# Attention probabilities turned by VectorE and moved to their key partitions through a DRAM scratch, instead of transposed by TensorE

### Which function is being tuned?

```python
mod = (_silu(L0_c) @ L0_wmod).reshape(L0_c.shape[0], 6, 1, -1)
sa, ca, ga, sb, cb, gb = (mod[:, 0], mod[:, 1], mod[:, 2], mod[:, 3], mod[:, 4], mod[:, 5])
h = _layernorm(x, axis=-1) * (1 + ca) + sa
# attention, per batch and head
k, q, v = (jnp.einsum('ihd,bpd->biph', W, h) for W in (W_K, W_Q, W_V))
scores = jnp.einsum('biph,biqh->biqp', k, q)
attn = jax.nn.softmax(masked / jnp.sqrt(jnp.float32(d_head)), axis=-1)   # causal
z = jnp.einsum('biqp,biph->biqh', attn, v)
out = jnp.einsum('df,bqf->bqd', W_O, z_flat)
x = x + ga * out
h = _layernorm(x, axis=-1) * (1 + cb) + sb
x = x + gb * ffn(h)      # 2 shared experts, 6 routed ones, hidden width 256 each
```

### What does the change do?

The probabilities no longer pass TensorE. VectorE turns each 32x32 block of a tile by its own transpose into `turned`; the SP queue stores a group of four tiles (2 MB for the upper one, 1 MB for the lower) to a DRAM scratch by one transfer, waits for it, and loads it by four transfers, each to 32 key partitions. ScalarE makes the hi part and GpSimd the lo part, both from SBUF. The values product of a unit moves to the next slot, its lower outputs to the one after. The values are projected untransposed for two heads at once, every second slot; even slots carry this work. GpSimd multiplies the output weights by ga, both batches are normalised before the first unit, and the second batch's are kept in DRAM, so that the units of both batches follow each other. The first expert steps are mixed with the end of attention, and the residual enters the feed-forward sum at its start, divided by gb, where it was added at the end. The diff, cut to its core (`T` is `turn`, `M` is `row_max`):

```diff
+    p_dram = [nc.dram_tensor(f"p_scratch{g}", (P, 4, 4 * (g + 1) * P), F32, kind="Internal").ap() for g in range(2)]
...
+    P_PARTS = [[(j, 1, j) for j in range(4)],
+               [(0, 2, 0), (2, 2, 0)] + [(4 + j, 1, j) for j in range(4)]]
...
+        turned = [sb(f"turned{g}", [P, 4, 4 * (g + 1), 4, Q4], F32, attn) for g in range(NG)]
+        probs = sb("probs", [P, 2 * S], F32, attn)
...
+        def probs_tile(i):
+            return probs[:, P_AT[i]:P_AT[i] + P * (i + 1)]
...
+        def p_part(pT, g, part):
+            j, n, t = part
+            return pT[g][:, :, j:j + n, t:4, :].rearrange("p r j t i -> p r (j t i)") if t == 0 else \
+                pT[g][:, :, j, t:4, :].rearrange("p r t i -> p r (t i)")
...
+            def move_probs(U, g):
+                sp.wait_ge(turn_done, QT * U + (QT if g == 0 else TPG))
+                sp.dma_start(p_dram[g], turned[g][:, :, :, :, :].rearrange("p c j t i -> p c (j t i)")) \
+                  .then_inc(p_stored[g], 16)
+                sp.wait_ge(p_stored[g], 16 * U + 16)
+                blocks = p_dram[g].rearrange("(r p) c f -> c p r f", r=4)
+                for col in range(4):
+                    sp.dma_start(pT_lo[g][Q4 * col:Q4 * (col + 1)].bitcast(F32).rearrange("p r j t i -> p r (j t i)"),
+                                 blocks[col]).then_inc(p_moved[g], 16)
...
+            def slot(U, head=None, wo_head=None, pair=None):
+                if head is not None:
+                    load_qk(U + 2, head)
+                if wo_head is not None:
+                    load_wo(U, wo_head)
+                move_probs(U, 1)
+                move_probs(U, 0)
+                if pair is not None:
+                    load_wv(*pair)
...
+            def split_probs(U, g):
+                for k, part in enumerate(P_PARTS[g]):
+                    pool.wait_ge(p_hi_done, NPP * U + (0 if g else len(P_PARTS[1])) + k + 1)
+                    nc.gpsimd.tensor_tensor(p_part(pT_lo, g, part), p_part(pT_lo, g, part).bitcast(F32),
+                                            p_part(pT_hi, g, part).bitcast(F32), ALU.subtract).then_inc(p_lo_done, 1)
...
+            def slot(U, par, b=0, b_wo=None, pair=None):
+                split_qk(U + 1, first_of(U - 1, 1 - par) + PROJ[Q0] + 1)
+                split_wo(U - 1, b if b_wo is None else b_wo, first_of(U, par) + OUT_LOW + 4)
+                if pair is not None:
+                    split_wv(pair)
+                split_probs(U, 1)
+                split_probs(U, 0)
...
-            def p_round(unit, i, part=slice(None)):
-                for k in GROUPS_OF[i][part]:
-                    _, j, n = P_GROUPS[k]
-                    act.wait_ge(pT_done, NPG * unit + k + 1)
-                    nc_act.activation(p_block(pT_hi, i, j, n), p_bank(k, n), ACT.Copy).then_inc(p_hi_done, 1)
...
+            def p_round(U, g):
+                act.wait_ge(p_moved[g], MOVES * U + MOVES)
+                for part in P_PARTS[g]:
+                    nc_act.activation(p_part(pT_hi, g, part), p_part(pT_lo, g, part).bitcast(F32), ACT.Copy) \
+                          .then_inc(p_hi_done, 1)
...
+                softmax_exp(U, par, 7)
+                softmax_exp(U, par, 6)
+                softmax_exp(U, par, 5)
+                softmax_exp(U, par, 4)
+                z_round(at + PV_HIGH, 1, bank_of(par, PV_HIGH))
+                softmax_exp(U, par, 3)
+                softmax_exp(U, par, 2)
+                z_round(at + PV_LOW, 0, bank_of(par, PV_LOW))
+                softmax_exp(U, par, 1)
+                softmax_exp(U, par, 0)
+                if not has_next:
+                    return
+                proj(K0)
+                proj(K1)
+                proj(Q1)
+                p_round(U, 1)
+                proj(Q0)
                 p_round(U, 0)
...
-            def p_rest(unit, i, part=slice(None)):
-                for k in GROUPS_OF[i][part]:
-                    _, j, n = P_GROUPS[k]
-                    dve.wait_ge(p_hi_done, NPG * unit + k + 1)
-                    v.tensor_tensor(p_block(pT_lo, i, j, n), p_bank(k, n), p_block(pT_hi, i, j, n).bitcast(F32),
-                                    ALU.subtract).then_inc(p_lo_done, 1)
...
+            def turn(U, i, first=False):
+                g = i // TPG
+                dve.wait_ge(exp_done, QT * U + QT - i)
+                if first:
+                    dve.wait_ge(turned_zeroed, NG)
+                elif i % TPG == TPG - 1:
+                    dve.wait_ge(p_moved[g], MOVES * U)
+                v.transpose(turned[g][:, :, 0:i + 1, i % TPG, :].rearrange("p c j i -> p j c i"),
+                            probs_tile(i).rearrange("p (j c k) -> p j c k", c=4, k=Q4)).then_inc(turn_done, 1)
...
+                M(7)
+                M(6)
+                T(7)
+                for t in range(TPG):
+                    low(t)
+                low_ready()
+                T(6)
+                M(5)
+                M(4)
+                T(5)
+                z_rest(U - 1, 1 - par, halves, 1, bank_of(par, PV_HIGH))
+                M(3)
+                M(2)
+                T(4)
+                z_rest(U - 1, 1 - par, halves + 1, 0, bank_of(par, PV_LOW))
+                M(1)
+                M(0)
+                T(3)
...
+                high(0, OUT_HIGH[0])
+                proj(K0)
+                T(2)
+                high(1, OUT_HIGH[1])
+                proj(K1)
+                T(1)
+                T(0)
...
-            def p_transpose(unit, i, used, part=slice(None)):
-                pe.wait_ge(exp_done, QT * unit + i + 1)
-                for k in GROUPS_OF[i][part]:
-                    _, j0, n = P_GROUPS[k]
-                    used(k)
-                    for j in range(n):
-                        last = nc.tensor.transpose(ps_t[P_BANK[k]][:, j * P:(j + 1) * P],
-                                                   probs[:, i % 2, (j0 + j) * P:(j0 + j + 1) * P], ident[:, :])
-                    last.then_inc(pT_done, 1)
...
-            def v_transpose(unit, g, bank):
-                pe.wait_ge(vT_copied, 2 * unit + g + 1)
-                for j in range(4):
-                    last = nc.tensor.transpose(bank[:, j * P:(j + 1) * P], vT[:, g, j * P:(j + 1) * P], ident[:, :])
-                last.then_inc(vtr_done, 1)
...
+            def project_v(pair, k, bank):
+                if k == 0:
+                    pe.wait_ge(wv_split, pair + 1)
+                for half in range(2):
+                    cols = slice((2 * k + half) * P, (2 * k + half + 1) * P)
+                    dst = bank[:, half * 2 * P:(half + 1) * 2 * P].rearrange("p (e h) -> p e h", e=2)
+                    for dc in range(DC):
+                        last = product(dst, (hT_hi[:, dc, cols], hT_lo[:, dc, cols]),
+                                       (wv_hi[:, :, dc, :], wv_lo[:, :, dc, :]), dc == 0, dc == DC - 1)
+                last.then_inc(bank_filled, 1)
...
+            def values(U, par, g, bank):
+                at = 0 if g else len(P_PARTS[1])
+                left = as_left(bank)
+                for k, (j0, nj, t) in enumerate(P_PARTS[g]):
+                    pe.wait_ge(p_lo_done, NPP * U + at + k + 1)
+                    for j in range(j0, j0 + nj):
+                        last = product(left[:, :, t:4, :].rearrange("p r t i -> p r (t i)"),
+                                       (v_hi[:, j, par], v_lo[:, j, par]),
+                                       [pT[g][:, :, j, t:4, :].rearrange("p r t i -> p r (t i)")
+                                        for pT in (pT_hi, pT_lo)], j == 0, j == 4 * g + 3)
+                last.then_inc(bank_filled, 1)
...
+                scores(U, 7)
+                scores(U, 6)
+                for t in range(TPG):
+                    low(t)
+                scores(U, 5)
+                scores(U, 4)
+                free(at + PV_HIGH)
+                if par == 1 and low_out:
+                    pe.wait_ge(bank_emptied, first_of(U - 1, 0) + V_PAIR + 4)
+                values(U - 1, 1 - par, 1, bank_of(par, PV_HIGH))
+                pe.wait_ge(bank_emptied, before[1] + 1)
+                scores(U, 3)
+                scores(U, 2)
+                free(at + PV_LOW)
+                values(U - 1, 1 - par, 0, bank_of(par, PV_LOW))
+                scores(U, 1)
...
+                for k in range(4):
+                    high(k, OUT_HIGH[k])
+                    proj(k)
+                if par == 0:
+                    for k in range(4):
+                        free(at + V_PAIR + k)
+                        project_v(pair, k, bank_of(par, V_PAIR + k))
```

More of the change, by code:

```diff
@@ L138, in block_kernel @@
[L138 to L145, removed]
@@ new lines, in block_kernel @@
+        ga_row = sb("ga_row", [P, D], F32, attn)
+        attn.close()
+        P_AT = [P + W, 6 * P, S + 5 * P, 0, S, 0, S, 0]
+        P_AT[0] = 4 * P
+        w_gd = [None, None]
+        w_gd[1] = [sb(f"w_gd_{part}1", [P, 2, HC * D], F32R) for part in ("hi", "lo")]
```

(252 more changed lines are left out.)

1536 lines of the change are left out of this document (600 added, 936 removed).

### Where does the old version spend its time?

One profiled execution on the slowest core, in us unless ns is written; L12 is line 12 of the kernel. 1 busy time (PEld: TensorE's weight loads), 2 busy tenths in 40 slices (PEclk: granted clock), 3 DMA queues, 4 the chain that ended last, 5 costly groups with the idle time before them and its releaser, 6 DMA issues.

```text
span 1915.1 us, 26813 instructions
## 1 busy us (share of the span) xinstructions
PE 1850.2 (97%) x9240; PEld 1538.0 (80%) x9240; DVE 1086.9 (57%) x1943; ACT 707.6 (37%) x1449; POOL 441.3 (23%) x329
## 2 busy tenths in 40 slices
PE   6999999999999979999999999999889999999997
PEld 4788888888888868888888888888666788888886
DVE  6656666566665675656656566565756333333336
ACT  3444444444444454444444444443552111111111
POOL 2311312113121203231212312123122202211205
PEclk9999999999999999999999999998999999999999
DMA  4100001000010211000100001005130000000013
GB/s 170 39 23 22 27 22 38 22 22 27 22 38 22 72 44 39 23 28 22 39 22 22 27 22 38 5 5 198 53 114 33 1 33 34 33 0 33 0 44 131
DMA packets 27042, 77.16 MB, mean 40 GB/s; under 512 B 2149, under 2 KB 2149, under 8 KB 26234
## 3 DMA queue, kind: packets, MB, share of 16 engines
q1 hardware_dynamic: 27002, 76.63, 11.3%
HBM read 66.14 MB, written 10.49 MB: 40 GB/s over the span
## 4 chain that ended last, share of the span: by engine, by line
PE 91%; DVE 5%; ACT 2%; issue 1%; POOL 1%; DMA 0%; POOLq 0%; SPq 0%; DVEq 0%
PE ps_g L1219 17%; PE ps_g L1221 17%; PE ps_g L1220 17%; PE ps_s L1277 10%; PE ps_t L1287 6%; PE ps_s L1219 6%; PE ps_s L1221 6%; PE ps_s L1220 6%; PE ps_t L1219 1%; PE ps_t L1221 1%; PE ps_t L1220 1%; DVE st L797 1%; PE ps_t L1267 1%; PE ps_g L1267 1%; DVE acc L904 1%
## 5 line engine op out<-in xcount | busy, mean ns | idle before, releaser
L619 ACT ACTIVATE probs<-ps_s,nmax 128x128 f32<-128x128 f32 (+7 forms) x256 | 190.6, 745 | 318.9 <-DVE nmax L880 318.9
L1219 PE MATMUL ps_g<-hT_hi,wqkv_hi 128*128 128x512 f32 x736 | 292.4, 397 | 8.3 <-DVE ga_row L852 2.7
L1221 PE MATMUL ps_g<-hT_hi,wqkv_lo 128*128 128x512 f32 x736 | 287.9, 391 | 0.0
L1220 PE MATMUL ps_g<-hT_lo,wqkv_hi 128*128 128x512 f32 x736 | 287.6, 391 | 0.0
L887 DVE TENSOR_TENSOR pT_lo<-ps_t,pT_hi 128x512 fp32r<-128x512 f32 (+3 forms) x384 | 202.1, 547 | 87.8 <-ACT pT_hi L627 84.7
L904 DVE SCALAR_TENSOR_TENSOR acc<-ps_g,rinv,acc 128x512 f32<-128x512 f32 x256 | 189.6, 743 | 42.3 <-PE ps_g L1221 42.1
L627 ACT ACTIVATE pT_hi<-ps_t 128x512 fp32r<-128x512 f32 (+3 forms) x384 | 177.4, 490 | 77.8 <-PE ps_t L1287 77.8
L880 DVE TENSOR_REDUCE nmax<-ps_s 128x1 f32<-128x128 f32 (+7 forms) x256 | 194.0, 758 | 8.7
L465 POOL TENSOR_TENSOR wqkv_hi<-wqkv_raw,ones 128x512 fp32r<-128x512 f32 x96 | 100.0, 1042 | 348.1 <-PE ps_g L1221 310.3
L1287 PE MATMUL ps_t<-ident,probs 128*128 128x128 f32 x1152 | 174.8, 274 | 3.4 <-DVE pT_lo L887 3.3
L465 POOL TENSOR_TENSOR wo_hi<-wo_raw,ones 128x512 fp32r<-128x512 f32 x32 | 33.4, 1045 | 619.9 <-PE ps_g L1221 619.9
(11 more groups left out here) (217 smaller groups left out, 3678.5 us busy)
## 6 DMA issues: line engine op xcount, KB each, us to landing
wqkv_raw<-w_attn SPq DMA_DIRECT2D x32, 768.0 KB, 4.2
wf_land<-w_routed SPq DMA_DIRECT2D x6, 1538.0 KB
wo_raw<-w_attn SPq DMA_DIRECT2D x32, 256.0 KB, 3.1
x_sb<-x_in SPq DMA_DIRECT2D x4, 1024.0 KB, 7.7
xb<-x_in SPq DMA_DIRECT2D x4, 1024.0 KB, 7.7
x2b<-x_scratch SPq DMA_DIRECT2D x4, 1024.0 KB, 7.3
wmod<-w_mod SPq DMA_DIRECT2D x3, 1024.0 KB, 10.0
F<-w_mod SPq DMA_DIRECT2D x3, 1024.0 KB, 7.8
```

The lines of the kernel that those rows point to most:

```text
L619: nc_act.activation(probs[:, i % 2, 0:pieces * n].rearrange("p (a n) -> p a n", n=n), ps_s[i % 2][:, 0:pieces, 0:n], ACT.Exp, bias=nmax[:, ...
L1219: mm(out, stat[0], mov[0], start=first, stop=False)
L1220: mm(out, stat[0], mov[1], start=False, stop=False)
L1221: return mm(out, stat[1], mov[0], start=False, stop=last)
```

### How fast was the old version?

| what | value |
|---|---|
| time, median of 3 runs | 1918.99 us (1915.88 to 1923.42) |
| the profiled execution | 1916.94 us, its span 1915.1 us |
| TensorE busy | 1850.2 us, 97% |
| VectorE busy | 1086.9 us, 57% |
| ScalarE busy | 707.6 us, 37% |
| GpSimd busy | 441.3 us, 23% |
| DMA | 77.16 MB, mean 40 GB/s |
| first and last row maximum of attention | 60.2 and 1350.0 us |
| chain that ended last | TensorE 91%, VectorE 5%, ScalarE 2% |

### Did it help?

The edit cost 8.5% of the run time.

The kernel takes 2082.39 us (median of 4 runs, 2079.51 to 2085.7), against 1917.74 us before (median of 4 runs): ratio 1.0854, 95% interval 1.0825 to 1.0882. The prediction was 1868 us, within 1750 to 1955 us.

What follows compares the result with a forecast made beforehand. TensorE was taken to set attention's pace, with most of its relief lost to the way round through DRAM: 1919 - 147 + 144 - 48, or 1868 us, 8 times in 10 between 1750 and 1955 us.

Steps and rivals of the forecast that it cites:

- TensorE is relieved of its transposes: Attention units: 36 + 8 transposes fewer, saving TensorE 4.6 us per unit, 147 us over 32 units, if TensorE stays the limit.
- The way round through DRAM: Attention units: storing and reloading the probabilities loses 4.5 us per unit, 144 us in all, most of TensorE's saving.
- The legs: Each store or load of 2 MB takes 8 us; upper group lands 4 us into the next slot, lower 8 us.
- The slower case: 2 MB legs take 11 us, sharing engines; odd slots lose another 6 us, 96 us in all: 1964 us. Slower overall: 0.23.
- Even slots hide the delay: In attention, even slots have 11.5 us more TensorE work, which hides the delay, so only odd slots lose.
- GpSimd's subtractions and the weights behind them: Odd slots: GpSimd subtracts for 11.6 us per unit, then splits weights the upper output projection awaits: about 10 us lost.
- The scores' hold: Odd slots: ScalarE rounds the transferred probabilities before the next slot's first exponential, holding the scores about 6 us.
- 9 us a pair: Attention: the loss for one odd and one even slot together, 4.5 us per unit.
- VectorE off the path, without more load: Attention: VectorE, busy 49.8 of 84 us, gains no load and stays off the path.
- The edges: Outside the units: the new order saves 48 us at the batch change, the experts' start and the last GpSimd additions.
- the 30 forecast: Between the two batches: removing the drain saves about 30 us.
- The 18 us at the experts' start and at the end: Removing the drain at the experts' start saves about 15 us, and GpSimd's last additions about 3 us.

### Why was the prediction wrong?

- **TensorE is relieved of its transposes, about 4.6 us per unit, 147 us in all: right, but it could not show in the time.** Before, TensorE was busy throughout and a unit took 39.9 us. When only an eighth of the upper and a quarter of the lower group's bytes were moved, TensorE was busy 29.4 us in an odd and 41.1 us in an even slot, 35.3 us per unit: 4.6 us less. That kernel took 1823.5 us, 98 us less than the kernel before measured beside it. (44 transposes at 0.68 us for six are 5.0 us, not 4.9; it changes little.)
- **The way round through DRAM gives 4.5 us per unit back, 144 us in all: right in kind, mis-sized, and this is the step that failed.** A unit takes 45.7 us where TensorE needs 35.3 us, so the round trip costs 10.4 us per unit, 5.9 us more than forecast, or 189 us over 32 units, of the 214 us by which the whole was missed. (The lower clock behind the gaps, told below, is in these 10.4 us.) The main cause of the slowdown is this round trip, in a loop from unit to unit: last tile turned, lower group stored, loaded, rounded, next unit's first exponential, scores. With few bytes of both groups moved the kernel took 259 us less (1823.5 instead of 2082.39 us). The loop has a second branch, over the upper group to the rounding of the last q projection, behind which TensorE's bank comes free: with the lower group's bytes cut alone the kernel still took 1984.23 us.
- **The legs.** I had taken 8 us for each 2 MB leg and let the lower group land 4 us after the upper. The upper group came about as forecast: its store landed in 6.3 us and its loads needed about 12 us (issued at 410.40 us, rounded from 422.42 us), because four loads to 32 partitions each ran at 218 GB/s, where the store behind them reached 437 GB/s once they were through. The lower group was the one mis-sized: ScalarE could round it only 9.6 us after the upper one (at 432.02 us). Its store, 1 MB, stood behind the upper loads in the queue and landed after 12.2 us; its loads took another 7.3 us. With the upper group's bytes cut alone, the same store landed in 3.9 us and the kernel took 1870.35 us, which is 212 us less. With one load per group to all 128 partitions it took 1935.44 us, 147 us less. The slower case (11 us a leg, 1964 us) had the sharing of the engines in it, but no leg was summed in the order in which the queue holds it.
- **Even slots hide the delay behind their 11.5 us of values projection: wrong.** The estimate for TensorE alone is 29.5 us for an odd and 40.9 us for an even slot. From upper store to upper store they took 43.7 us (404.12 to 447.78) and 47.8 us (447.78 to 495.60), so both lose, some 14 and 7 us. In an even slot ScalarE rounds the projected values only behind the lower group, so that part of the work waits as well.
- **GpSimd's subtractions and the weights behind them cost about 10 us in an odd slot: wrong for this kernel.** With the subtractions left out it took 2088.41 us, no faster. The scores' hold of some 6 us was right (TensorE waited 5.9 us for them at 434.7 us). How a hold of 6 us and one of 10 us made 9 us a pair was not worked out, and without GpSimd's part the sum would have come out lower still. But GpSimd stands close: with ScalarE's rounding of the lower group put later, the weights were split late and the kernel took 2239.16 us.
- **VectorE off the path, without more load: right for the load, not for the path.** It was busy 1048.1 us, 1086.9 us before; its 256 transposes took 193.7 us. But the last turned tile starts the lower store, and VectorE's share of the chain that ended last rose from 5% to 11%.
- **The edges give 48 us: for the smaller part.** Around the change of batch, two units took 101.1 us before (widest row maxima at 644.73 and 745.87 us), 21 us over the usual 79.9 us. After, they took 98.7 us (843.60 to 942.30), some 7 us over the usual 91.5 us. So about 14 us of the 30 forecast came. The 18 us at the experts' start and at the end did not come: from the last row maximum to the end it is 568.8 us against 565.1 us. (The parts are rough and add up to some 13 us more than the 214 us missed.)
- **Not foreseen: TensorE's clock.** After a gap of 5.4 us in its work the granted clock was 0.50, the 1.2 GHz level; the next twelve score matmuls took 3.89 us of the chain, where the same two tiles took 1.95 us before (1.06 and 0.89 us). Over the span the granted clock was 0.928 instead of 0.988.

### What carries over to other kernels?

Before work is moved from a busy engine to transfers, lay the transfers out in the order of their queue and follow the data from its last producer to its first consumer, back to the producer: if this ring is longer than the engine's relieved slot, the ring sets the pace and the relief is lost. A small, urgent transfer behind a large one costs the large one's time, so its own size says little. Where a load can go to all 128 partitions in one transfer rather than to 32 in four, the same bytes here took about 9 us instead of 12.

### What did the runs show of the hardware?

- Loads to 32 partitions each kept the DMA engines busy (9 tenths) at 218 GB/s, half of the 437 GB/s of the store behind them. One load to all partitions landed 2 MB in 8.8 us, with the store queued behind it.
- In one queue a store of 256 KB took 10.5 us behind 2 MB of loads, and 1 MB 12.2 us; 1 MB took 3.9 us behind 256 KB of loads.
- After a gap of 5.4 us TensorE's granted clock was 0.50, and it was still 0.50 from 434.7 to 439.8 us, after a second gap of 5.9 us (a 512-column matmul 0.43 us instead of 0.23 us in the chain). So here a wait cost more than its length.
- VectorE's 32x32 transpose of 128x1024 float32 took up to 1246 ns, about the 1226 ns of the longest row maximum over as many columns; its output was strided.
